# Score banks worked as two halves in sixteen steps, with block-diagonal maxima

**Profile.** The page is one execution under the profiler, slowest core; times in us unless marked ns, Lnnn a source line. Parts: engine busy times, 40 slices in busy tenths (PEclk is TensorE's granted clock), DMA queues, the critical chain, the costliest instruction groups (busy, mean ns, idle before and its releaser), DMA issues. The chain is left out here.

```text
span 5564.3 us, 121964 instructions
## 1 busy us (share of the span) xinstructions
PE 4849.6 (87%) x49748; PEld 3694.4 (66%) x49748; DVE 2729.0 (49%) x5445; ACT 1951.2 (35%) x2675; POOL 1123.4 (20%) x1220
## 2 busy tenths in 40 slices
PE   6777786999999959999997888888888888888887
PEld 5666675888888848888885555555555555555554
DVE  4555653222222248778784444444544454445453
ACT  1111111111111125555553444444444444444443
POOL 2332332111111123444341111110111011101110
PEclk8888887999999979999998999999999999999999
DMA  3444332122112112212211000000000000000000
GB/s 75 66 66 66 66 68 79 54 60 63 57 58 51 35 60 65 66 57 64 64 60 34 10 15 16 17 13 17 13 17 17 14 13 17 14 17 13 17 13 13
DMA packets 200941, 222.60 MB, mean 40 GB/s; under 512 B 23696, under 2 KB 183440, under 8 KB 200528
## 3 DMA queue, kind: packets, MB, share of 16 engines
q1 hardware_dynamic: 182624, 178.46, 12.3%
q0 software_dynamic: 17920, 37.84, 2.8%
HBM read 128.10 MB, written 88.29 MB: 39 GB/s over the span
## 5 line engine op out<-in xcount | busy, mean ns | idle before, releaser
L1818 DVE TENSOR_REDUCE d_mx<-d_S 128x8 f32<-128x1024 f32 x512 | 601.1, 1216 | 514.4 <-PE d_S L1991 514.3
L1889 ACT ACTIVATE d_pt<-d_S 128x1024 f32<-128x1024 f32 x512 | 496.4, 1021 | 497.9 <-PE d_S L2010 497.9
L855 PE MATMUL b_yp<-b_w,b_mid 128*128 128x256 f32 x2560 | 562.1, 380 | 2.0 <-issue 1.4
L855 PEld LDWEIGHTS b_yp<-b_w,b_mid 128*128 128x128 f32 x2560 | 483.1, 190 | 74.6 <-issue 10.6
L2007 PE MATMUL d_S<-d_mxT,d_sel 32*128 32x128 f32 x4096 | 331.8, 313 | 212.6 <-DVE d_mx L1818 120.2
L1287 PE MATMUL c_yp<-c_w,c_hid 128*128 128x256 f32 x2048 | 464.9, 380 | 0.9 <-DVE c_x L1187 0.9
L1287 PEld LDWEIGHTS c_yp<-c_w,c_hid 128*128 128x128 f32 x2048 | 384.2, 190 | 65.2 <-issue 16.1
L2007 PEld LDWEIGHTS d_S<-d_mxT,d_sel 32*128 32x128 f32 x4096 | 207.5, 191 | 290.7 <-DVE d_mx L1818 186.2
L766 ACT ACTIVATE b_mid<-b_mp,b_b 128x512 f32<-128x512 f32 x160 | 110.3, 689 | 807.7 <-PE b_mp L129 807.7
L2010 PE MATMUL d_S<-d_qT,d_kT 32*128 32x128 f32 x8192 | 386.8, 304 | 0.0
L1991 PEld LDWEIGHTS d_S<-d_kT,d_qT 32*128 32x128 f32 x8192 | 252.4, 186 | 161.9 <-issue 128.1
(11 more groups left out here) (206 smaller groups left out, 9082.0 us busy)
## 6 DMA issues: line engine op xcount, KB each, us to landing
expert_rows<-b_y SPq DMA_DIRECT2D x40, 512.0 KB, 2.7
a_x<-in_x SPq DMA_DIRECT2D x32, 512.0 KB, 7.9
x_rows<-a_x SPq DMA_DIRECT2D x32, 512.0 KB, 6.9
x1n_rows<-a_x1n SPq DMA_DIRECT2D x32, 512.0 KB, 8.7
b_w<-in_ew SPq DMA_DIRECT2D x16, 1024.0 KB, 5.5
c_x<-x_rows SPq DMA_DIRECT2D x32, 512.0 KB, 3.9
x_rows<-c_x SPq DMA_DIRECT2D x32, 512.0 KB, 2.9
d_x<-x_rows SPq DMA_DIRECT2D x32, 512.0 KB, 3.8
```

What stands on the lines that cost most here:

```text
L855: last = nc.tensor.matmul(yp[g.u][t // 2][:, t % 2, :], mid[g.u][:, f, t * P:(t + 1) * P], w2[e.u][:, f, :], start=(f == 0), stop=(f == FT ...
L1818: nc.vector.tensor_reduce(m[:, 2 * k:2 * k + 2, NU * r:NU * r + NU], S[:, 2 * k:2 * k + 2, :].rearrange("p e (b s) -> p e b s", b=NU), AX. ...
L1889: nc.scalar.activation(pt[i % 2][:, 2 * k:2 * k + 2, :], S[:, 2 * k:2 * k + 2, :], ACT.Exp, scale=SCALE).then_inc(e_ok.sem, 1)
```

**Old kernel.**

| | before |
|---|---|
| median of 3 runs | 5562.29 us (5558.68 to 5570.06) |
| the profiled execution | 5566.11 us |
| its span | 5564.3 us |
| TensorE matmul busy (PE) | 4849.6 us, 87% |
| TensorE weight load busy (PEld) | 3694.4 us, 66% |
| VectorE busy (DVE) | 2729.0 us, 49% |
| ScalarE busy (ACT) | 1951.2 us, 35% |
| GpSimd busy (POOL) | 1123.4 us, 20% |
| mean granted TensorE clock | 0.947 of full speed |

**Reference program.**

```python
def _L1_ffn_ref(x, norm_w, router_w, router_b, qkv_w, proj_w, proj_b, out_w):
    D = 256; E = 4; C = 4; DC = 64; H = 2; DH = DC // H
    residual = x                                  # x is (128, 128, 256)
    mean = jnp.mean(x, axis=-1, keepdims=True)
    var = jnp.mean((x - mean) ** 2, axis=-1, keepdims=True)
    xn = (x - mean) / jnp.sqrt(var + EPS) * norm_w
    gate = jax.nn.softmax(xn @ router_w.T + router_b, axis=-1)
    xc = xn.reshape(B, T, C, DC)
    qkv = jnp.einsum('btcd,ekd->btcek', xc, qkv_w).reshape(B, T, C, E, 3, H, DH)
    q, k, v = qkv.transpose(4, 0, 2, 3, 5, 1, 6)
    attn = jax.nn.softmax(jnp.einsum('bcehtd,bcehsd->bcehts', q, k) * scale, axis=-1)
    y = jnp.einsum('bcehts,bcehsd->bcehtd', attn, v)
    y = y.transpose(0, 4, 1, 2, 3, 5).reshape(B, T, C, E, DC)
    y = jnp.einsum('btced,eod->btceo', y, proj_w) + proj_b[None, None, None, :, :]
    out = jnp.einsum('btceo,bte->btco', y, gate).reshape(B, T, D)
    return residual + out @ out_w.T
```

**Patch.** S is worked in halves of two experts. A group has sixteen steps instead of eight; in each, the scores of one half and the natural scores of the other half, of a head three or two further on, are issued as one block, graph by graph. The transposed maxima are no longer copied as they are: VectorE multiplies them by a 0/1 pattern into four blocks (one per graph) that hold only that graph's maxima, so that one selection matmul of 512 columns an expert replaces four of 128 with selections of their own. Projection is split in two, each half on its bank. The other work, VectorE's small steps included, is spread anew over the sixteen steps, and the copy of k of the last pair of heads moves from VectorE to ScalarE.

```diff
@@ -1336,53 +1336,34 @@
 
 
 def attention_order():
-    jobs = [
-        [(0, "qk", 2, "k"), (0, "v", 1, 0)],
-        [(0, "turned", 1), (0, "qk", 3, "q"), (0, "v", 1, 1)],
-        [(0, "qk", 3, "k"), (0, "gates"), (1, "rows")],
-        [(-1, "spread", 0), (1, "qk", 0, "q"), (0, "turned", 2), (1, "router")],
-        [(-1, "spread", 1), (1, "qk", 0, "k"), (-1, "spread", 2)],
-        [(-1, "spread", 3), (1, "qk", 1, "q"), (0, "turned", 3)],
-        [(-1, "proj"), (1, "qk", 1, "k"), (1, "v", 0, 0)],
-        [(-1, "fin", 0), (1, "qk", 2, "q"), (1, "turned", 0), (-1, "fin", 1), (1, "v", 0, 1)],
-    ]
-    after_score = [
-        [(1, "normalise"), (1, "normalise again")],
-        [],
-        [(-1, "high part")],
-        [],
-        [(2, "load")],
-        [],
-        [],
-        [],
-    ]
-    after_first = [
-        [],
-        [(-1, "inverse", b) for b in range(NU)] + [(-1, "gate sums")],
-        [(-1, "low part"), (0, "residual"), (1, "scale")],
-        [],
-        [(1, "exp gates")],
-        [],
-        [(2, "statistics")],
-        [],
-    ]
+
+    first = {0: (0, "v", 1, 0), 1: (0, "v", 1, 1), 2: (0, "qk", 3, "q"), 3: (0, "qk", 3, "k"), 4: (1, "rows"),
+             5: (1, "qk", 0, "q"), 6: (1, "qk", 0, "k"), 7: (1, "qk", 1, "q"), 8: (1, "qk", 1, "k"),
+             9: (1, "v", 0, 0), 10: (-1, "spread", 3), 11: (-1, "proj", 0), 12: (-1, "fin", 0), 13: (-1, "fin", 1),
+             14: (1, "qk", 2, "q"), 15: (1, "qk", 2, "k")}
+    second = {1: (0, "gates"), 5: (1, "router"), 7: (-1, "spread", 0), 8: (-1, "spread", 1), 9: (-1, "spread", 2),
+              10: (1, "v", 0, 1), 11: (-1, "proj", 1)}
+    other = {0: [(0, "residual")], 1: [(-1, "inverse", 0)], 2: [(-1, "inverse", 1)], 3: [(-1, "inverse", 2)],
+             4: [(-1, "inverse", 3), (-1, "gate sums"), (2, "load")], 6: [(-1, "high part"), (-1, "low part")],
+             7: [(1, "exp gates")], 8: [(2, "statistics", 0)], 9: [(2, "statistics", 1)], 10: [(2, "roots")],
+             12: [(2, "normalise")], 13: [(2, "normalise again", 0)], 14: [(2, "normalise again", 1)]}
     order = []
-    for i in range(CH):
-        group, k = (0, i - 1) if i else (-1, CH - 1)
-        ahead = (0, "nat", i + 3) if i + 3 < CH else (1, "nat", i + 3 - CH)
-        order.append((0, "score", i))
-        order += after_score[i]
-        order.append(jobs[i][0])
-        order += after_first[i]
-        order.append((group, "value", k, 0))
-        early = Turn.reader(jobs[i][0]) == "dve"
-        if early:
-            order += [jobs[i][1], ahead, (group, "value", k, 1)]
-        else:
-            order += [(group, "value", k, 1), ahead, jobs[i][1]]
-        if i == 0:
+    for s in range(2 * CH):
+        if s % 4 == 2:
+            p = (s + 2) // 4
+            order.append((p // (CH // 2), "turned", p % (CH // 2)))
+        i = (s + 1) // 2
+        order.append((i // CH, "score", i % CH, (s + 1) % 2))
+        i = s // 2 + 3
+        order.append((i // CH, "nat", i % CH, s % 2))
+        order.append(first[s])
+        order += other.get(s, [])
+        i = (s - 1) // 2
+        order.append((i // CH, "value", i % CH, (s + 1) % 2))
+        if s == 0:
             order.append((-1, "sums"))
-        order += jobs[i][2:]
+        if s in second:
+            order.append(second[s])
     return order
 
...
+        return Turn.READER[use[1]]
 
     @staticmethod
     def banks(use):
...
             return (1,)
-        if what == "fin":
...
+    def beside(self, use):
+
+        n = self.order.index(use) + 1
+        return self.order[n] if n < len(self.order) and self.order[n][1] == "nat" else None
 
...
         spread = sb("spread", [P, CH, P], F32R)
         pick = sb("pick", [P, 2 * NU])
-        sel = sb("sel", [P, 2 * NU, P], F32R)
+        sums_of_pick = sb("sums_of_pick", [P, 2])
+        own = sb("own", [P, NU])
+        sel = sb("sel", [P, 2, P], F32R)
...
         mx = [sb(f"mx{k}", [P, E1, R]) for k in range(2)]
-        mxT = [sb(f"mxT{k}", [P, P], F32R) for k in range(2)]
+        mxT = [sb(f"mxT{k}", [P, NU, P], F32R) for k in range(2)]
...
                                     AX.X, ALU.add).then_inc(setup, 1)
             dve.wait_ge(setup, 17)
-            nc.vector.tensor_copy(sel[:, :, :], pick[:, :].rearrange("p (k a) -> p k a", a=1)
-                                  .to_broadcast([P, 2 * NU, P])).then_inc(setup, 1)
+            nc.vector.tensor_reduce(sums_of_pick[:, :], pick[:, :].rearrange("p (r b) -> p r b", r=2), AX.X, ALU.add)\
+              .then_inc(setup, 1)
+            nc.vector.tensor_reduce(own[:, :], pick[:, :].rearrange("p (r b) -> p b r", r=2), AX.X, ALU.add)\
+              .then_inc(setup, 1)
+            dve.wait_ge(setup, 19)
+            nc.vector.tensor_copy(sel[:, :, :], sums_of_pick[:, :].rearrange("p (k a) -> p k a", a=1)
+                                  .to_broadcast([P, 2, P])).then_inc(setup, 1)
             dve.wait_ge(products, 1)
             for k in range(2):
...
                     elif what == "nat":
-                        i = use[2]
+                        _, _, i, k = use
                         r, m = i % 2, mx[i // 2 % 2]
-                        dve.wait_ge(nat_ok.sem, nat_ok.at(g, i + 1))
-                        if r == 0 and not (isinstance(g.n, int) and g.n == 0 and i < CH // 2):
+                        dve.wait_ge(nat_ok.sem, nat_ok.at(g, 2 * i + k + 1))
+                        if (r, k) == (0, 0) and not (isinstance(g.n, int) and g.n == 0 and i < CH // 2):
 
                             p = i // 2
                             dve.wait_ge(wrote_bank, t.value((use[0], "turned", p - 2) if p >= 2
                                                             else (use[0] - 1, "turned", p + 2), "pe"))
-                        for k in range(2):
-                            nc.vector.tensor_reduce(m[:, 2 * k:2 * k + 2, NU * r:NU * r + NU],
-                                                    S[:, 2 * k:2 * k + 2, :].rearrange("p e (b s) -> p e b s", b=NU),
-                                                    AX.X, ALU.max, negate=True).then_inc(mx_ok.sem, 1)
+                        nc.vector.tensor_reduce(m[:, 2 * k:2 * k + 2, NU * r:NU * r + NU],
+                                                S[:, 2 * k:2 * k + 2, :].rearrange("p e (b s) -> p e b s", b=NU),
+                                                AX.X, ALU.max, negate=True).then_inc(mx_ok.sem, 1)
                     elif what == "turned":
                         p = use[2]
                         written(dve, t, use)
-                        dve.wait_ge(s_ok.sem, s_ok.at(g, 2 * p - 2))
-                        read(t, nc.vector.tensor_copy(mxT[p % 2][:, :], bank[:, 1, 0:P]), use)
+                        dve.wait_ge(s_ok.sem, s_ok.at(g, 4 * p - 4))
+                        read(t, nc.vector.tensor_tensor(
+                            mxT[p % 2][:, :, :],
+                            bank[:, 1, 0:P].rearrange("p (a q) -> p a q", a=1).to_broadcast([P, NU, P]),
+                            own[:, :].rearrange("p (b a) -> p b a", a=1).to_broadcast([P, NU, P]), ALU.mult), use)
...
                         rows = y[g.u][:, 2 * k:2 * k + 2, :]
                         read(t, nc.vector.tensor_tensor(rows, bank[:, :, :], rows, ALU.mult), use)
                     elif what == "proj":
+                        cp = use[2]
                         written(dve, t, use)
                         dve.wait_ge(o_ok.sem, o_ok.done(g, 1))
-                        read(t, nc.vector.tensor_copy(oT[:, :, :], bank[:, :, :]), use)
...
-                        act.wait_ge(s_ok.sem, s_ok.at(g, i + 1))
+                        _, _, i, k = use
+                        act.wait_ge(s_ok.sem, s_ok.at(g, 2 * i + k + 1))
                         act.wait_ge(a_ok.sem, a_ok.at(g, 2 * (i - 1)))
-                        for k in range(2):
-                            nc.scalar.activation(pt[i % 2][:, 2 * k:2 * k + 2, :], S[:, 2 * k:2 * k + 2, :], ACT.Exp,
-                                                 scale=SCALE).then_inc(e_ok.sem, 1)
+                        nc.scalar.activation(pt[i % 2][:, 2 * k:2 * k + 2, :], S[:, 2 * k:2 * k + 2, :], ACT.Exp,
+                                             scale=SCALE).then_inc(e_ok.sem, 1)
...
+            def natural_ready(t, use):
+                free(t, use, (use[0], "qk", use[2] // 2, "q"), (use[0], "qk", use[2] // 2, "k"))
+
+            def natural(use, b):
+
+                _, _, i, k = use
+                for e in (2 * k, 2 * k + 1):
+                    last = nc.tensor.matmul(S[:, e, tokens(b)], qkT[0][rows_of(e), i, tokens(b)],
+                                            qkT[1][rows_of(e), i, tokens(b)], start=True, stop=True)
+                return last
+
             def body(t):
+                done = []
                 for use, g in t.steps():
                     what = use[1]
...
-                    elif what == "nat":
-                        i = use[2]
```

(123 more changed lines are left out.)

2 lines of the change are left out of this document (removed).

**Predicted.** The score bank's turn was taken to keep TensorE, the busiest engine, idle in the attention stage. 5,562 us less 200 of waits plus 41 of TensorE work gave about 5,403; predicted 5,400 us, from 5,310 to 5,495.

**After the run.** The kernel now needs 1.6% less time.

| | before | after |
|---|---|---|
| median | 5563.91 us (5558.68 to 5570.06, 4 runs) | 5475.06 us (5473.32 to 5477.67, 4 runs) |
| ratio to before, 95% interval | | 0.9835 (0.9823 to 0.9848) |
| span of the profiled execution | 5564.3 us | 5471.5 us |
| mean granted TensorE clock | 0.947 | 0.932 |

A forecast was written before the change was run, and what follows sets the result against it.

The forecast's parts named there:

- Idle time, forecast at 200 us less: Attention stage: of some 340 us TensorE idle, 251 us of waits could go; with a fifth remaining, 200 us saved.
- the waits for the score bank and the shared banks: Attention stage: waits for maxima, turned maxima and banks, 166.5 us over 1,660 us, scaled to 251 us that could go.
- a fifth of them: Attention stage: a fifth of the 251 us of removable waits remains as new waits of the shared banks.
- the stops put down to issue: Attention stage: 31.9 us of TensorE idle time over 1,660 us, forecast to stay.
- The first part: Attention stage: bank and maxima waits worth 251 us could go, a fifth remaining as new waits, so 200 us saved.
- The second step: Attention stage: the 31.9 us of stops put down to issue stay as they are.
- TensorE's own work, forecast at 41 us more: Attention blocks: two mixed blocks take 2.7 to 2.9 us instead of 2.64; 0.16 us a head over 256 heads.
- The rival, that halves of two experts leave the array half empty: Mixed blocks: experts not four abreast, 1.32 us more a head, 338 us against 200 saved, about 5,700 us; slower 0.06.
- The wide selection, which the prediction took as about even: Score blocks: sixteen 128-column selections per head become four of 512, only two side by side; TensorE's work hardly shrinks.

**Why the prediction was right in direction and too high in the gain.**

The main cause of the 89 us: TensorE no longer waits for the score bank's turn. Before, all four score banks went together from natural scores to two maxima (2.36 us), to scores, to two exponentials (1.94 us), and TensorE had not enough other work to fill that. As two halves it has. In the attention stage its idle time fell by 157 us, and the wait for the maxima fell from 79.4 us to 0.3 in a window of some 1,650 us. That the turn set the pace is shown by the kernel before with maxima over half of the scores: VectorE's pass fell from 1,216 to 681 ns and the kernel from 5,550 to 5,376 us.

The halves alone would not have paid. With four selections of 128 columns an expert put back in place of the one of 512, TensorE's idle time was 203 us less than before the change, but its busy time 219 us more, and the kernel took 5,586 us against 5,550 on that chip. So the 89 us need both parts. The wide selection in the kernel before, without halves, was not tried, and how much it would give alone is open. As an estimate: two selections of 512 columns add 0.22 us to a block of 32 matmuls for scores (1.32 us mixed, against 1.10 for the natural block before), so a score block would take about 1.32 instead of 1.54 us, which over 256 heads is some 56 us, if four experts on their own rows cost no more than two.

Point by point:

- **Idle time, forecast at 200 us less, was 157 us less.** The forecast named the waits for the score bank and the shared banks, let a fifth of them come back as new waits, and took the stops put down to issue (idle time for which the profile shows no wait) as fixed. The first part held: in the window from 3,060 to 5,500 us all other waits of over 0.15 us fell from 282 to 101 us, with 45.4 us of new waiting ahead of the transpose of the maxima, for VectorE's read of the spread bank, in the 101. The second step failed: each of the 13 jumps back to the loop's head stops TensorE twice instead of once, 84.9 us in place of 46.5. With 32 satisfied waits put ahead of the loop, and nothing else changed, the second stop was gone in all 13 turns and the kernel took 5,411 us instead of about 5,459 on that chip (0.9835 x 5,550).
- **TensorE's own work, forecast at 41 us more, was 65 us more busy time, for another reason.** The forecast took two mixed blocks to be 0.16 us longer than the two blocks of a head before. They were not longer: 2.64 us at the full clock, as before. The term should have been zero; that busy time rose as forecast is luck. What grew was time at the lower clock, 1.2 instead of 2.4 GHz, from 85 to 242 us of some 2,290; each of the added 157 us does half the work, up to 78 us. Over a third of the added time follows the loop's turns. The rest of the 242 us, 123 us, started in 19 cases behind the wait ahead of the transposed maxima (65 us) and in 15 behind the router's matmuls (58 us). Moving the router away cut the half clock outside the loop turns from 112 to 61 us, but the stops of the loop got longer in the same run, so its price in time stays open. That the granted clock could fall had no place in the sum at all. The Trainium skill, "TensorE: Matmul & The Clock Gate", section "What's actually happening", says that the default state is the throttled one and that activity releases it; the loop's turns agree, as v took 2.08 us there and 1.13 elsewhere.
- **The rival, that halves of two experts leave the array half empty, has its condition shown.** With the two half blocks one after the other instead of mixed, a step's scores took 1.88 us instead of 1.32, which is 1.12 us a head where the rival put 1.32, and the kernel took 5,849 us. The mixing held it off. The Trainium skill, "TensorEngine Tiling (Array Packing)", section "Key Properties", says that tiles work independently and in parallel; the 1.32 us of four experts against 1.88 us agree.
- **The wide selection, which the prediction took as about even, is what makes the halves pay.** With the four narrow selections put back, a mixed block took 1.54 us instead of 1.32. So halving loses about 0.44 us a head on TensorE and the one selection of 512 columns gives it back; the sum of 2.64 us hides both. Why the narrow ones cost so much in a mixed block was not tried; the traces show twelve matmuls and twelve weight loads more a head.

The second stop depends on where the loop's code lies: the shift removed it, with the same work. The Trainium skill, "Runtime: NRT & Kernel Launch", section "Instruction fetch mechanics", says that code is fetched in blocks of 256 instructions, in sequence, and that a taken branch out of the fetched blocks stalls for a fetch. That a loop head just ahead of a block's end needs a second fetch at once would fit this and the six matmuls between the two stops, but it is not shown: the place of the head in a block was not read off.

**What to carry to other kernels.**

Where a buffer passes TensorE, VectorE, TensorE and ScalarE in turn, and TensorE waits at it, halves with the opposite halves' work interleaved remove the wait; check first what a half costs on TensorE, as here 0.22 us a block for narrow selections and 0.56 us for unmixed blocks each made the kernel slower than before (5,586 and 5,849 us against 5,550). Once the idle time is gone, look at the loop's turns and at the granted clock: count the stops put down to issue in each turn, and try a shift of the code by a few dozen instructions. Work that VectorE must hand back to TensorE (here the turned maxima) belongs ahead of a long block of TensorE, not behind it: with the transpose of the maxima behind the block the kernel took 5,645 us, against 5,411 with it ahead.

**What the runs showed of the hardware.**

- The stops at a loop's turn depend on the code's position: with the same work, the shift by 32 instructions took the second one away. Seen were 13 x 1 stop of 2.7 to 4.6 us before, 13 x 2 of 2.8 to 3.8 us after, 13 x 1 of 2.9 to 3.4 us with the loop shifted by 32 instructions, 13 x 1 of 5.9 to 6.9 us with the same shift and the router in another step, and 13 x 1 of 2.9 to 4.7 us with the same shift and the transpose of the maxima behind the block.
- TensorE with less idle time (92% busy instead of 86.5% in the window from 3,060 to 5,360 us) was granted less clock, 0.95 instead of 0.98. At or just ahead of every fall of the clock between 3,060 and 5,350 us in the kernel after lay a loop's stop (119 us), the wait of 1.3 to 1.5 us ahead of the transposed maxima (65 us), or the router's sixteen matmuls of four columns, with 0.4 us of idle time or less (58 us).
- Matmuls of two experts on their half of the array's rows, issued block after block with those of the other half, overlap in part at the seam: 1.88 us for the two blocks, against 1.32 us mixed.
